# A recurrent kernel's step: two candidate products and two forget-gate products change places

## The edit

The helper `products` gets an offset, `skip`, so that it can write the second group of a gate alone. Of the four low-weight products of g, the two of group 3 move behind f's last product; two of f's products with the high weights and the high state (group 0) move ahead of the wait for the low part.

```diff
-            def products(bank, w, part, slot, g0, g1, stop):
+            def products(bank, w, part, slot, g0, g1, stop, skip=0):
                 first = max(slot - 3, 0)
                 for g in range(g0, g1):
-                    at = OWN + SPAN * (g - g0) - B * (slot - first)
+                    at = OWN + SPAN * (g - g0 + skip) - B * (slot - first)
...
                 products(i_ps, whl, 0, slot, 4, 6, False)
-                products(g_ps, whl, 0, slot, 2, 4, False)
+                products(g_ps, whl, 0, slot, 2, 3, False)
+                products(f_ps, whh, 0, slot, 0, 1, False)
                 pe.wait_ge(lo_ready, T + 1)
                 high_halves(i_ps, slot, 4, 6).then_inc(i_full, 1)
-                products(f_ps, whh, 0, slot, 0, 2, False)
+                products(f_ps, whh, 0, slot, 1, 2, False, 1)
                 products(f_ps, whh, 1, slot, 0, 2, True).then_inc(f_full, 1)
+                products(g_ps, whl, 0, slot, 3, 4, False, 1)
                 products(g_ps, whh, 0, slot, 2, 4, False)
                 products(g_ps, whh, 1, slot, 2, 4, True).then_inc(g_full, 1)
```

## The program it belongs to

```python
def step(carry, xw_t):
    prev_h, prev_c = carry
    a = xw_t + prev_h @ Wh
    i = jax.nn.sigmoid(a[:, :Hdim])
    f = jax.nn.sigmoid(a[:, Hdim:2 * Hdim])
    o = jax.nn.sigmoid(a[:, 2 * Hdim:3 * Hdim])
    g = jnp.tanh(a[:, 3 * Hdim:])
    next_c = f * prev_c + i * g
    next_h = o * jnp.tanh(next_c)
    return ((next_h, next_c), next_h)
```

## The kernel as it stood

| | |
|---|---|
| time, median of 3 runs | 2658.4 us (2656.91 to 2658.86) |
| profiled execution: its own time, its span | 2657.01 us, 2655.2 us |
| PE busy (share of the span) | 2600.0 us (98%) |
| DVE, ACT, POOL busy | 1827.2, 1410.8, 654.6 us |
| granted TensorE clock, mean | 0.995 of full speed |
| one product of f, g or o with the high weights (L1348, 128x32) | 176 ns, 4096 of each gate |
| wait of VectorE's f multiplication (L1696) for the f sigmoid | 103.1 us in all, 512 steps |

### One profiled run, no edit

One profiled execution on the slowest core, in us unless ns is written; L12 is line 12 of the kernel. 1 busy time (PEld: TensorE's weight loads), 2 busy tenths in 40 slices (PEclk: granted clock), 3 DMA queues, 4 the chain that ended last, 5 costly groups with the idle time before them and its releaser, 6 DMA issues. The chain is left out here.

```text
span 2655.2 us, 95884 instructions
## 1 busy us (share of the span) xinstructions
PE 2600.0 (98%) x37206; PEld 2248.4 (85%) x37206; DVE 1827.2 (69%) x6081; ACT 1410.8 (53%) x5238; POOL 654.6 (25%) x1009
## 2 busy tenths in 40 slices
PE   7999999979999999999999998999999999999999
PEld 6888888858888888888888887888888888888887
DVE  6676677747666666666666666577777777777776
ACT  4555555536555555555555555555555555555553
POOL 0132234502222222122212222222222222222220
PEclk9999999989999999999999999999999999999999
DMA  5443344226554555455555554000000000000000
GB/s 177 147 131 127 127 146 150 99 101 206 177 178 152 192 183 179 149 193 177 176 169 193 174 174 152 22 9 10 8 9 8 8 9 10 8 8 9 8 8 12
DMA packets 129619, 277.16 MB, mean 104 GB/s; under 512 B 17958, under 2 KB 45862, under 8 KB 123144
## 3 DMA queue, kind: packets, MB, share of 16 engines
q1 hardware_dynamic: 124584, 253.27, 29.3%
q0 software_dynamic: 3584, 14.70, 1.4%
q10 hardware_dynamic: 1088, 4.19, 0.4%
HBM read 173.55 MB, written 98.57 MB: 102 GB/s over the span
## 5 line engine op out<-in xcount | busy, mean ns | idle before, releaser
L1059 POOL TENSOR_TENSOR prob<-prob,rinv 128x512 f32<-128x512 f32 x256 | 259.9, 1041 | 830.9 <-DVE rinv L1105 829.3
L995 ACT ACTIVATE prob<-prob,nmax 128x512 f32<-128x512 f32 x256 | 184.5, 721 | 164.6 <-DVE nmax L1097 164.6
L1529 ACT ACTIVATE f_ps<-f_ps 128x16 f32<-128x16 f32 x512 | 86.0, 168 | 349.6 <-PE f_ps L1348 349.6
L1112 DVE COPY dist<-dist_ps 128x320 f32<-128x320 f32 x256 | 124.9, 488 | 120.4 <-PE dist_ps L815 120.4
L1575 POOL TENSOR_TENSOR now<-share,now 128x128 f16<-128x128 f32 x248 | 106.4, 429 | 341.6 <-DVE hs L1707 200.6
L1348 PE MATMUL f_ps<-hs,whh 128*128 128x32 f16 x4096 | 180.0, 176 | 0.0
L1348 PE MATMUL g_ps<-hs,whh 128*128 128x32 f16 x4096 | 179.8, 176 | 0.0
L1348 PE MATMUL o_ps<-hs,whh 128*128 128x32 f16 x4096 | 179.8, 176 | 0.0
L1682 DVE SCALAR_TENSOR_TENSOR acc<-ffn_ps,pick,acc 128x128 f32<-128x128 f32 x512 | 173.7, 341 | 1.8 <-PE ffn_ps L1434 1.6
L1097 DVE CUSTOM_DVE_ANT_0 prob<-bank,prob 128x512 f32<-128x512 f32 x256 | 170.1, 685 | 2.0 <-DMA prob<-skew 1.4
L1434 PE MATMUL ffn_ps<-weh,hs 128*128 128x512 f16 x512 | 171.0, 377 | 0.0
(11 more groups left out here) (248 smaller groups left out, 8608.8 us busy)
## 6 DMA issues: line engine op xcount, KB each, us to landing
skew<-dist SPq DMA_DIRECT2D x256, 320.0 KB, 2.7
prob<-skew SPq DMA_DIRECT2D x256, 256.0 KB, 2.9
raw<-in_w_dram SPq DMA_DIRECT2D x46, 1024.0 KB, 5.2
part<-context SPq DMA_DIRECT2D x34, 1024.0 KB, 4.9
context<-split POOLq DMA_DIRECT2D x8, 1024.0 KB, 5.0
raw_w<-in_wqkvo_dram SPq DMA_DIRECT2D x5, 1024.0 KB, 7.4
x_raw<-in_xT_dram SPq DMA_DIRECT2D x9, 512.0 KB, 5.8
x<-in_xT_dram ACTq DMA_DIRECT2D x4, 1024.0 KB, 11.4
```

The costliest lines, as they stand in the source:

```text
L995: act.activation(prob[:, i, :], prob[:, i, :], ACT.Exp, scale=-1.0, bias=nmax[:, i:i + 1], accum_out=total[:, i:i + 1]).then_inc(exp_done, 1)
L1059: pool.tensor_tensor(prob[:, i, :], prob[:, i, :], rinv[:, i:i + 1].to_broadcast([P, L]), ALU.mult).then_inc(prob_done, 1)
L1112: dve.tensor_copy(dist[:, q, HALF_WIN:WIN], dist_ps[1][:, 0:HALF_WIN]).then_inc(dist_right, 1)
```

## On the chip

Run time stayed within half a per cent, down by 0.18%.

The changed kernel took 2654.95 us (median of 20 runs) against 2659.97 us for the kernel before (20 runs): a ratio of 0.9982, 95% interval 0.9975 to 0.9988. That is 0.18% or about 4.8 us faster, small but clear of the scatter. The span of the profiled execution fell from 2655.2 to 2652.5 us, at a mean granted clock of 0.995 in both.

A forecast was written before the change was run, and what follows sets the result against it. The prediction took the serial loop of 512 steps as the bound, with g's branch limiting the scan's gain. From 2658.4 us it took off 512 x 3.5 ns = 1.8 us, giving 2656.6 us, between 2652.6 and 2659.8.

The forecast's parts named there:

- the likeliest case: Whole kernel: 3 to 4 ns less per loop step, 512 x 3.5 ns = 1.8 us, so 2656.6 us.
- The loop bounds the end there: From about 1,680 us on: a serial loop of 512 time steps, some 1.91 us each, with product count unchanged.
- TensorE works through a step without a pause: Within each loop step: the tensor engine was said to work through its products without stopping.
- Only f comes earlier, by two products of 25 ns: Hand-overs from the tensor engine: the forget gate's comes 50 ns earlier; those of the other gates keep their place.
- The scan can gain no more than the 10 to 20 ns: At the scan: g's unmoved branch is ready only 10 to 20 ns before f's, which caps the gain.
- The tanh behind the scan may not come closer to o's sigmoid than about 0.12 us: Scalar engine behind the scan: if 0.12 us is the least distance, the tanh gains about 10 ns; 3 to 4 taken.
- The sum for the full 10 ns: Whole loop: if every step gained the full 10 ns, 5.1 us less, giving 2653.3 us.
- The three branches of f, g and the output gate (o) are balanced to about 10 ns: Around the scan and the tanh behind it: all three gates' branches were said to be balanced to about 10 ns.
- the way to slower: Tensor engine: one more accumulation bank change per step, if costing 25 ns, gives 2671.2 us; chance of slower 0.08.
- Twelve products still stand ahead of the wait for the hidden state's low part: Tensor engine, ahead of the low-part wait: the change leaves the count of products there at twelve.

## Afterwards

### Why the prediction was right about the scan and too low in its size

I forecast 2656.6 us, 1.8 us below 2658.4, within 2652.6 to 2659.8, with 71% on a difference of at most 0.2%. Measured was a ratio of 0.9982, which on 2658.4 us is 2653.6 us: inside the range and within 0.2%, but a gain of 4.8 us, over twice the 1.8 us given for the likeliest case. The interval of the ratio, 0.9975 to 0.9988, reaches past 0.998, so that the result lies within 0.2% and not beyond it is partly luck.

The main cause of the gain: before the change the scan, VectorE's instruction that forms the new cell, waited for the branch of the forget gate (f), which was ready some 10 ns later than that of the candidate (g); the change hands f on 48 ns earlier (its last product ends 949 ns into a step instead of 997, counted from the write of the hidden state's high part), and the scan then starts as soon as the candidate's tanh allows, 1437 ns into a step instead of 1446. A step falls from 1912 to 1903 ns, and 511 steps make 4.9 us.

Point by point:

- *The loop bounds the end there, and no product is added or removed.* Right: 511 steps fell by 4.9 us, which is the whole measured gain. That TensorE works through a step without a pause was not quite so: in 15 of 16 steps it stops for the high part of the state, and before the change f's first product then came 44 ns (median) behind the product before it instead of 25.
- *Only f comes earlier, by two products of 25 ns.* Right: 48 ns earlier, while the last products of g and o end within 2 ns of where they did. The Trainium skill's page "TensorE: Matmul & The Clock Gate" (Back-to-back issue gap) gives a floor of about 25 ns between the starts of small matmuls. The trace agrees: products of 32 columns start 25 ns apart.
- *The scan can gain no more than the 10 to 20 ns by which g's branch is ready ahead of f's.* Right: it gained 9.6 ns. Runs in which f came 25 ns and 100 ns earlier instead of 50 both gave 1902 ns a step. An advance of 25 ns is already more than this path can use.
- *The tanh behind the scan may not come closer to o's sigmoid than about 0.12 us, so I take 3 to 4 ns of a step.* This is the step that failed. I had read a least distance of 0.12 us out of two pairs of rows, and both of those distances were made by something else: the g tanh started 37 ns behind g's last product, as f's and o's sigmoids did behind theirs, so it waited for PE and not for the scalar engine; and the cell's tanh started 34 ns behind the scan's end before and after. The distance from o's sigmoid shrank from 127 to 116 ns with the change, and to 91 ns where one product of g was left out and one of o done twice; that kernel took 0.994 times the time before. So the tanh took the scan's full 9.6 ns, and the term was 9.5 ns of a step, not 3.5. The sum for the full 10 ns, 5.1 us, which I had worked out and set aside, was the better one.
- A row that was there showed it: the i sigmoid started 0.08 us behind the f sigmoid (81 ns in the mean), on the same engine. The Trainium skill's page "ScalarE: Activation LUTs" (What ACT_TABLE_LOAD costs) says that back-to-back activations overlap by about 93 ns. From that one would estimate 168 - 93 = 75 ns between two starts; the trace shows 80 at the closest between two activations, 5 ns more.
- *The three branches of f, g and the output gate (o) are balanced to about 10 ns.* True of f and g alone. The tanh came as close as 91 ns to o's sigmoid, so o's branch had at least 127 - 91 = 36 ns of room before the change.
- *A further bank change might cost 25 ns of a step* (the way to slower). It did not: from f's first product to the end of o's last one a step took 1316 ns both before (232 to 1548) and after (233 to 1549), with six bank changes and with seven.
- *Twelve products still stand ahead of the wait for the hidden state's low part.* Right, but what this is worth I had not said. With g's two products moved but f's two not put ahead of that wait, so that ten stood there, a step took 1942 ns and the kernel 1.0065 times the time before: PE stood still until the low part had come, and g's last product ended 39 ns later. The twelve products ahead of the wait cover it.

Not every step gained. In every sixteenth one, where the transposes for the next block stand in front of f's products, a step took 1963 ns before and 1961 after. The trace shows why: there f's first product follows the product before it by 25 ns, without a stop, and starts 298 ns into the step before the change and 308 after, against 228 in the other steps. TensorE's own stream sets that step, so an earlier scan brings hardly anything. In the four variants too, with 1881 to 1942 ns for the mean step, that step took 1962 to 1964 ns.

### What to carry to other kernels

Where several branches meet in one wait, measure how much later the last is than the next: that difference, not the work taken off the last branch, is what can be gained, here 10 ns for 50. A short distance between two instructions on one engine is a least distance only if nothing else released the second one; look for the closest pair on that engine before you call it a limit. When a product is moved behind a wait, something must take its place in front of it, or the engine stands still and the branches behind pay.

### What was not expected of the hardware

In this loop a stop of TensorE costs more than the time that it waits. In the unbroken stream, products start 25 ns apart; behind a stop the second product starts 38 to 39 ns after the first, in the kernel before (behind the wait for the high part) as in the one with no products of f put ahead of the wait for the low part. These 14 ns, with 27 ns of waiting, made the 39 ns by which g came late there. In every sixteenth step, where there is no stop for the high part, the distance is 26 ns. A change of the accumulation bank, on the other hand, showed no cost: a step's products took 1316 ns with six changes and with seven.
